# Row maxima transposed by fp32r products with the identity, and the value products one head later in the masked layer

## The edit

The transposes of the maxima become plain products: the same fp32r tile is the stationary operand without a cast to fp32, the moving operand is an fp32r copy of the identity, which VectorE makes at the start, and TensorE waits for that copy once. In the masked layer the value products of the next batch stand at head 6 on TensorE, not 5, and their copy on ScalarE at head 7, not 6.

```diff
-    "v": (7, 5),
+    "v": (7, 6),
...
-    "a_v": (8, 6),
+    "a_v": (8, 7),
...
+        ident_r = sb("ident_r", [P, P], F32R)
...
             eng.tensor_copy(ident_bf[:, :], ident[:, :])
+            eng.tensor_copy(ident_r[:, :], ident[:, :]).then_inc(cast_ready, 1)
...
         def max_transposes(eng, l, b, half):
             a = att[l]
+            if l == 0 and b == 0:
+                eng.wait_ge(cast_ready, 2)
             bank = (BANK_M, BANK_O[0])[half]
             eng.wait_ge(a.m_split, b * 2 + half + 1)
             for st in range(2):
                 for i in range(NT):
-                    mm = eng.transpose(ps[0:2 * HPS, bank, st * S + i * P:st * S + (i + 1) * P],
-                                       max_split[:, i, half, st, :, :].bitcast(F32).rearrange("p m j -> p (m j)"),
-                                       ident[:, :])
+                    mm = eng.matmul(ps[0:2 * HPS, bank, st * S + i * P:st * S + (i + 1) * P],
+                                    max_split[:, i, half, st, :, :].rearrange("p m j -> p (m j)"), ident_r[:, :],
+                                    start=True, stop=True)
             mm.then_inc(a.mT_ps, 1)
```

## The program it belongs to

```python
def _L1_xattn_ref(query, key, value, mask, Wq, bq, Wk, bk, Wv, bv, Wo, bo):
    q = _split_heads(query @ Wq + bq)
    k = _split_heads(key @ Wk + bk)
    v = _split_heads(value @ Wv + bv)
    scale = 1.0 / jnp.sqrt(jnp.asarray(DEPTH, q.dtype))
    logits = jnp.einsum('bhqd,bhkd->bhqk', q, k) * scale
    logits = logits + mask.astype(logits.dtype) * -1000000000.0
    attn = jax.nn.softmax(logits, axis=-1)
    out = jnp.einsum('bhqk,bhkd->bhqd', attn, v)
    out = out.transpose(0, 2, 1, 3).reshape(B, Sq, D_MODEL)
    return out @ Wo + bo
...
x = x + _L0_xattn_ref(_layernorm(x, axis=-1), ctx_1024, ctx_1024, ...)
x = x + _L0_ffn_ref(_layernorm(x, axis=-1), ...)
x = x + _L1_xattn_ref(_layernorm(x, axis=-1), ctx_1024, ctx_1024, mask_Bx1xSxS2_ik1, ...)
x = x + _L1_ffn_ref(_layernorm(x, axis=-1), ...)
```

## Baseline

| | |
|---|---|
| time, median of 3 runs | 520.16 us (518.18 to 520.24) |
| the profiled execution's span | 529.0 us |
| TensorE busy | 452.2 us (85%) |
| VectorE busy | 354.1 us (67%) |
| ScalarE busy | 300.9 us (57%) |
| GpSimd busy | 216.7 us (41%) |
| chain that ended last, by engine | TensorE 46%, VectorE 10%, issue 7%, ScalarE 4%, DMA 2% |
| chain, the line of the transposes of maxima | 1% |

### Its profile

How to read it: one execution, slowest core, us unless ns; L and a number is a source line. 1 busy time by engine, 2 the same in 40 slices (tenths; PEclk the granted TensorE clock), 3 DMA queues, 4 the chain that set the end, 5 groups by cost and what they waited for, 6 DMA issues and landing times.

```text
span 529.0 us, 11416 instructions
## 1 busy us (share of the span) xinstructions
PE 452.2 (85%) x3693; PEld 368.7 (70%) x3693; DVE 354.1 (67%) x1296; ACT 300.9 (57%) x649; POOL 216.7 (41%) x439
## 2 busy tenths in 40 slices
PE   4599989899988789957899999999998796899960
PEld 2377777677765678845777777777776496899960
DVE  6677877778782289878878778787785366244314
ACT  5247777667666468872565656656554653455530
POOL 3652272212317124446111135536445466466550
PEclk9999999989999989976999999999999999899995
DMA  6563323422407991042433353343200201222107
GB/s 216 160 189 122 94 85 99 122 72 74 133 3 289 425 415 78 1 144 81 131 120 99 93 153 110 101 138 120 74 23 23 72 17 48 64 81 78 52 15 239
DMA packets 36091, 61.56 MB, mean 116 GB/s; under 512 B 5609, under 2 KB 25898, under 8 KB 34624
## 3 DMA queue, kind: packets, MB, share of 16 engines
q1 hardware_dynamic: 33472, 56.20, 32.9%
q0 software_dynamic: 2272, 4.24, 2.5%
q10 hardware_dynamic: 288, 0.39, 0.2%
HBM read 31.45 MB, written 29.23 MB: 115 GB/s over the span
## 4 chain that ended last, share of the span: by engine, by line
PE 46%; DVE 10%; issue 7%; ACT 4%; DMA 2%; POOL 1%; DVEq 0%; POOLq 0%; SPq 0%; another core or an unknown queue 0%; ACTq 0%
PE ps L1856 6%; PE ps L1867 6%; PE ps L1665 6%; PE ps L1707 5%; PE ps L1625 5%; PE ps L1710 5%; DVE ps L1269 2%; ACT probs L998 2%; PE ps L1608 1%; PE ps L1834 1%; DMA k_blocks<-y_dram 1%; PE ps L1921 1%; DVE fa L1478 1%; PE ps L1641 1%; DVE conv_out L899 1%
## 5 line engine op out<-in xcount | busy, mean ns | idle before, releaser
L998 ACT ACTIVATE probs<-ps 128x512 f32<-128x512 f32 x256 | 147.0, 597 | 88.6 <-PE ps L1710 83.9
L1625 PE MATMUL ps<-k_blocks,q_stacks 128*128 128x256 f32 x512 | 121.6, 324 | 16.9 <-DMA k_blocks<-k_dram 7.7
L1269 DVE CUSTOM_DVE_ANT_0 ps<-ps,mask_q 128x256 f32<-128x256 f32 x256 | 102.5, 453 | 25.6 <-PE ps L1625 24.5
L1710 PE MATMUL ps<-q_stacks,k_blocks 128*128 128x256 f32 x512 | 105.7, 290 | 0.8 <-DMA q_stacks<-maxT 0.6
L1293 DVE TENSOR_REDUCE row_max<-ps 128x2 f32<-128x512 f32 x128 | 84.2, 686 | 29.5 <-PE ps L1625 28.3
L1710 PEld LDWEIGHTS ps<-q_stacks,k_blocks 128*128 128x128 f32 x512 | 87.3, 190 | 20.9 <-issue 11.0
L1625 PEld LDWEIGHTS ps<-k_blocks,q_stacks 128*128 128x128 f32 x512 | 83.6, 203 | 25.6 <-DMA k_blocks<-k_dram 9.8
L1665 PE MATMUL ps<-probs,v_aug 128*32 128x256 f32 x1024 | 69.2, 388 | 4.1 <-ACT probs L998 3.1
L794 POOL TENSOR_SCALAR max_split<-row_max 128x16 fp32r<-128x16 f32 x32 | 6.5, 205 | 134.5 <-issue 100.4
L1707 PE MATMUL ps<-mask_k,neg_mask_eye 128*128 128x512 f32 x128 | 54.6, 426 | 2.0 <-ACT probs L998 2.0
L730 POOL DMA_INDIRECT y_dram<-x_ring x39 | 39.2, 1005 | 29.5 <-issue 15.0
(11 more groups left out here) (213 smaller groups left out, 758.8 us busy)
## 6 DMA issues: line engine op xcount, KB each, us to landing
slots_dram<-x_ring SPq DMA_DIRECT2D x1, 10400.0 KB, 29.9
q_stacks<-q_dram SPq DMA_DIRECT2D x32, 256.0 KB
q_dram<-qk_parts SPq DMA_DIRECT2D x16, 384.0 KB, 3.7
k_dram<-qk_parts SPq DMA_DIRECT2D x16, 384.0 KB, 4.0
k_blocks<-k_dram SPq DMA_DIRECT2D x128, 48.0 KB
mask_in<-host_mask SPq DMA_DIRECT2D x8, 512.0 KB, 3.7
experts<-host_experts SPq DMA_DIRECT2D x1, 4096.0 KB, 39.3
x_ring<-slots_dram SPq DMA_DIRECT2D x39, 65.0 KB
```

The costliest lines, as they stand in the source:

```text
L998: eng.activation(probs[:, n // HPS % 2, n % HPS, :, :].rearrange("p k q -> p (k q)"), ps[:, head_bank(BANKS_T, n)[0], :], ACT.Exp).then_in ...
L1269: last = eng.tensor_tensor_reduce(out=scored, in0=scored, in1=mask_q[t % 2][:, i, :], scale=1.0, scalar=-3.0e38, op0=ALU.add, op1=ALU.max, ...
L1625: mm = eng.matmul(ps[:, bank, i * S:(i + 1) * S], q_stack[r][:, st, i * P:(i + 1) * P], k_blocks[r][:, st, j, :], start=True, stop=True)
L1710: mm = eng.matmul(ps[:, bank, k * S:(k + 1) * S], k_blocks[r][:, st, j, k * P:(k + 1) * P], q_stack[r][:, st, :], start=(l == 0), stop=(l ...
```

## Measured

The kernel now needs 0.7% less time.

The changed kernel took 515.26 us (median of 22 runs, 512.97 to 519.33) beside 520.27 us before (median of 22, 515.23 to 528.34). The ratio, taken over the fast runs alone, is 0.993, 95% interval 0.9907 to 0.9952: faster by 3.6 us, with 2.5 to 4.8 us inside the interval, where the medians are 5.0 us apart. The runs of one kernel spread by more than that: those of the changed kernel go from 512.97 us, at a mean granted clock of 0.968, to 519.33 us, at 0.950.

A forecast was written before the change was run, and what follows sets the result against it. The prediction took TensorE to bound both attention layers and summed 3 us (masked-layer transposes), 2 us (first-layer transposes) and 1.2 us (value products) to about 6 us, from 520.2 to 514.2 us, range 510.0 to 522.0.

The forecast's parts named there:

- What bounds: Both attention layers: TensorE is the limit, busy 20.33 of 21 us in the first, 20.89 of 21.5 us in the masked.
- One pass at 128 columns: Transposes of the maxima: in one pass each should cost about 0.06 us, instead of 0.115 us as two passes would.
- The rival: Transposes of the maxima: four passes each, 0.23 us instead of 0.115, 128 times, up to 15 us; about 532 us; slower 0.20.
- The saving of a call: Each call of four transposes of the maxima: costs 0.46 us before and saves 0.22 us in one pass.
- How much of it is on the path: Masked layer: nearly all, 14 to 16 calls, 3 us; first layer: TensorE's gaps take back about a third, 2 us.
- The value products: Masked layer: moved later they meet low parts already written; of 2.1 us wait in all, 1.2 us counted.
- the share allowed for: Value products' wait: 1.2 us counted of 2.1 us, since the next row maxima queue behind the same VectorE work.
- The sum: Whole kernel: 3 + 2 + 1.2, about 6 us saved, 520.2 becomes 514.2 us.

## Afterwards

### Why the prediction was right, and which of its terms were not

The measured outcome is a kernel faster by 3.6 us (ratio 0.993, 0.9907 to 0.9952; medians 520.27 and 515.26 us) where 6 us and 514.2 us were forecast. The main cause that is shown is the moved value products: they took 0.46 us off each of four masked batches, 1.8 us, on a TensorE that is full there. The fp32r transposes took a further 0.15 us off a steady masked batch and 0.13 us off one of the first layer, 2.2 us at most in all, and in the profiles 1.3 us was lost again to a lower clock where the expert part begins. What the transposes are worth in the whole time is not shown.

**What bounds.** It was said that TensorE limits both attention layers. It does: after the change it is busy for 20.89 of 21 us in the masked layer and the batch shortened from 21.48 to 20.85 us. But full is not the same as unblocked. The modelled busy time hid waits for VectorE of 0.15 us at a time, and those decided what half the transposes were worth.

**One pass at 128 columns.** A transpose was put at 0.06 us. That held: four take 0.24 us from their start to the next group. The rival, four passes for so narrow a product, is ruled out by that distance. Its sum was also added up wrong: 520.2 and 14.7 less 1.2 is 533.7 us and not 532. The Trainium skill, "TensorE: Matmul & The Clock Gate", section "Step-by-step: what each phase is for", has 55.6 ns as the measured distance of products of 128 columns at the full clock; the trace is near it, with 60 ns for these fp32r ones.

**The saving of a call, missed.** It was put at 0.22 us and was 0.15 us. The 0.46 us that a call cost before (0.44 us at head 2) was taken as 0.115 us for each transpose, two passes. From its start to the next group an fp32 call took 0.36 us, 0.09 us each; the other 0.085 us lay in the next group, which starts its successor 0.32 us later and not 0.235 us. After the change 0.055 us of that remains (0.29 us less 0.235 us). So it was no cost of the transposes that one pass could halve. A likely reason, argued and not tested, is that the wide weight load of the scores finds less product time to hide behind.

**How much of it is on the path, missed.** "Nearly all" of 14 to 16 calls in the masked layer was wrong: it was one call of two. With the call at head 11 alone put back to fp32 transposes the masked batch stayed at 20.88 us and the first layer's at 17.22 us; with the other call alone put back they were 21.02 and 17.36 us, all that the transposes had brought. In the masked layer the scores of head 12 reuse the bank of head 10 and start 0.05 us after VectorE has finished head 10's maxima, which stand behind the residual sum. With the residual sum one head later the call cost 0.30 us and not 0.45 us, but a wait of 1.10 us appeared before the scores of head 13 and the batch was 22.0 us. In the first layer the distance from the call at head 11 to the next call, at head 0, stayed at 5.31 us (136.04 to 141.35 us before, 133.37 to 138.68 us after): there GpSimd's split of the last maxima, which follows VectorE, sets the start of the next call. With one call of two at 0.13 to 0.16 us in all eight batches, the transposes would bring about 1.1 us in each layer, where 3 and 2 us were forecast. Even that counts every batch: beside the kernel with the value products alone, five of the seven intervals between projections were shorter in the masked layer, by 0.7 us together, and four of seven in the first, by 0.6 us; the others were equal or longer.

**The value products, undersized.** 1.2 us was counted, as if nearly half of the 2.1 us wait would return. The gap from start to start was larger than the wait shown: 0.93 us less 0.23 us is 0.70 us a batch, in the four batches that have it. 0.30 us returned before the scores of head 7, and the transposes of the normalised output, 0.20 us before the next group and 0.13 us after, gave another 0.07 us. Moved alone, the value products took the batch from 21.48 to 21.02 us; put back alone, they took it from 20.87 to 21.32 us. Four times 0.45 us is 1.8 us. The share that came back, 0.30 of 0.70 us, was about the share allowed for; the time it was taken from was put too small.

**The sum.** 1.1 + 1.1 + 1.8 is 4.0 us by the steady batches, less the 1.3 us at the entry to the expert part is 2.7 us; the measured 3.6 us has an interval of 2.5 to 4.8 us that holds both. With 0.6 and 0.7 us for the transposes it is 1.8 us, below that interval, so the steady batches do not account for the whole gain. Two terms too large and one too small came out within 2.4 us of the forecast saving. That the forecast time lies within 1.1 us of the measured median is in part luck: the same kernel had a median of 518.04 us in another set of runs.

**What stays open.** The timed comparisons do not separate the parts: the transposes alone gave a ratio of 1.0021 (0.9973 to 1.0069), the value products alone 0.9982 (0.9939 to 1.0025), each interval wider than the part. The split rests on steady batches in the profiles, which repeated within 0.07 us. The lower clock at the entry to the expert part goes with the fp32r transposes in all profiles but one. It stood in both profiles of the changed kernel and in that with only the call at head 2 put back, for 1.3 us each; with the value products put back, and with the call at head 11 put back, it cost 2.2 us. The two kernels with only fp32 transposes did not show it. The one with the residual sum later, which has fp32r transposes, did not either, so they are not enough for it, and what sets it off was not isolated. With 2.2 us lost there, the transposes alone come to nothing in the sum, as the ratio of 1.0021 has it.

Outside the steady batches, the changed kernel and the one with the value products alone differ by as much as the transposes are worth. From the first to the last projection of the first layer they took 119.1 to 119.2 us and 118.9 us; the changed kernel waited 1.29 us there for a DMA of the key blocks, as the kernel before did, and the other did not. Between the layers they took 100.8 and 103.1 us: from 251 to 257 us the granted clock was 0.89 and 0.85 in the two profiles of the changed kernel and 0.54 in the other. Whether the transposes have a part in either was not tested.

### What to carry to other kernels

On an engine whose busy time is modelled, read what a group costs from the starts around it, once at each place where it stands: the same four products were worth 0.15 us at one head and nothing at another. Then add up the batches that do get shorter, and look at the stretches between them: here one fall of the clock cost about as much as all the shorter transposes saved. Before a saving is counted on a full engine, look for the successor's release: if it starts a few hundredths of a microsecond after another engine ends, the saving turns into a wait. Moving work behind a wait can be worth more than the wait shown, 0.70 us where the row said 0.54, and part of it comes back at the next use of the engine that was late.

### What the runs showed of the hardware

A product of 128 fp32r columns with eight stationary columns runs at 0.06 us, close to 128 columns at 2.4 GHz (0.053 us); as an fp32 transpose it took 0.09 us, one and a half times that and not twice. The granted clock fell late in the kernel, to 0.60 in 4 us, in five of the six profiles of kernels with fp32r transposes and in neither of those without, and cost 1.3 to 2.2 us of a saving of about 4 us. What TensorE did just before does not tell the cases apart: it was busy for 2.15 of 4 us ahead of one such fall, and for 1.54 of 4 us in the kernel before, which kept 1.00 there.
